# Rounding and remainder of the softmax reciprocals on GpSimd instead of VectorE

### What is the reference?

```python
xn = _modulate(_layernorm(x, ln1_w, ln1_b), shift_a, scale_a)     # shift, scale = t_emb @ wt_attn + bt_attn
q, k, v = (heads(xn @ w + b) for w, b in ((wq, bq), (wk, bk), (wv, bv)))
attn = jax.nn.softmax(einsum('bhqd,bhkd->bhqk', q, k) / sqrt(hd), axis=-1)
out = einsum('bhqk,bhkd->bhqd', attn, v)
x = x + (out @ wo + bo)
xn = _modulate(_layernorm(x, ln2_w, ln2_b), shift_f, scale_f)     # from wt_ffn, bt_ffn
return x + (gelu(xn @ w1 + b1) @ w2 + b2)
```

### What was edited?

VectorE keeps the reciprocal; GpSimd does the rounding copy and the subtraction, one slot later in its own program, after its share of the probability tiles and before it adds the two halves of the same group's output. The wait that protects the tile moves with them.

```diff
                 def reciprocals(bb, g):
                     for i in range(2):
                         wait(dve, sum_landed[i], DMA * (8 * bb + 2 * g + 2))
-                    wait(dve, recip_row_landed, 2 * DMA * (NG * bb + g))
+                    wait(dve, recip_done, NG * bb + g)
                     dve.reciprocal(recips[:, 0, :], sums[:]).then_inc(recip_full, 1)
-                    wait(dve, recip_full, NG * bb + g + 1)
-                    dve.tensor_copy(r(recips[:, 1, :]), recips[:, 0, :]).then_inc(recip_hi, 1)
-                    wait(dve, recip_hi, NG * bb + g + 1)
-                    dve.tensor_tensor(r(recips[:, 2, :]), recips[:, 0, :], recips[:, 1, :],
-                                      ALU.subtract).then_inc(recip_done, 1)
...
+                def split_recips(bb, g):
+                    wait(pool, recip_full, NG * bb + g + 1)
+                    wait(pool, recip_row_landed, 2 * DMA * (NG * bb + g))
+                    pool.tensor_copy(r(recips[:, 1, :]), recips[:, 0, :]).then_inc(recip_hi, 1)
+                    wait(pool, recip_hi, NG * bb + g + 1)
+                    pool.tensor_tensor(r(recips[:, 2, :]), recips[:, 0, :], recips[:, 1, :],
+                                       ALU.subtract).then_inc(recip_done, 1)
...
                     for tau in range(64):
                         split_probabilities(b, live, tau)
+                        if tau - 1 in RECIP_AT and RECIP_AT[tau - 1][0] in live:
+                            rel, g = RECIP_AT[tau - 1]
+                            split_recips(b + rel, g)
                         if tau in ADD_HALVES_AT and ADD_HALVES_AT[tau][0] in live:
...
                 split_probabilities(NB, {-1}, 0)
+                split_recips(NB - 1, NG - 1)
                 add_halves(NB - 1, NG - 1)
```

### What does the profiler show before the change?

How to read it: one execution, slowest core, us unless ns; L and a number is a source line. 1 busy time by engine, 2 the same in 40 slices (tenths; PEclk the granted TensorE clock), 3 DMA queues, 4 the chain that set the end, 5 groups by cost and what they waited for, 6 DMA issues and landing times.

```text
span 484.8 us, 7667 instructions; the slowest of 8 cores (477.4 to 484.8 us)
## 1 busy us (share of the span) xinstructions
PE 444.4 (92%) x1926; PEld 326.1 (67%) x1926; DVE 320.3 (66%) x504; ACT 253.5 (52%) x456; POOL 142.6 (29%) x113
## 2 busy tenths in 40 slices
PE   5876999998899998899996968999998999999997
PEld 4255167776577766677762636788887888888885
DVE  2351469989898987879889884745538665433433
ACT  0353128888788878587787836532213533333310
POOL 5158002451231346635456332131068000000000
PEclk9799599999899999899999879999999999999999
DMA  7778162343406163341513130652121244233102
GB/s 196 239 192 284 45 149 81 78 90 84 94 17 145 29 140 114 79 99 34 133 25 110 33 90 12 185 175 89 49 81 45 95 167 173 88 102 116 43 2 87
DMA packets 28538, 49.57 MB, mean 102 GB/s; under 512 B 6608, under 2 KB 6736, under 8 KB 28496
## 3 DMA queue, kind: packets, MB, share of 16 engines
q1 hardware_dynamic: 28496, 49.08, 36.1%
HBM read 29.92 MB, written 2.10 MB: 66 GB/s over the span
## 4 chain that ended last, share of the span: by engine, by line
PE 71%; DVE 11%; issue 6%; DMA 5%; ACT 4%; SPq 2%; DVEq 0%; ACTq 0%
PE ps L605 17%; PE ps L499 17%; PE ps L530 6%; PE ps L443 5%; PE ps L395 5%; PE ps L521 4%; PE ps L481 4%; PE ps L417 4%; PE ps L483 4%; DMA stack<-staging 3%; PE ps L453 3%; DVE p_lo L872 3%; DVE neg_max L911 2%; DMA wt_raw_attn<-wt_attn 2%; SPq L1202 1%
## 5 line engine op out<-in xcount | busy, mean ns | idle before, releaser
L1070 POOL TENSOR_TENSOR p_lo<-p_full,p_hi 128x512 fp32r<-128x512 f32 x48 | 69.2, 1443 | 151.3 <-ACT p_full L745 150.7
L911 DVE TENSOR_REDUCE neg_max<-ps 128x1 f32<-128x512 f32 x128 | 86.4, 682 | 32.2 <-PE ps L530 31.8
L738 ACT ACTIVATE p_hi<-ps 128x512 fp32r<-128x512 f32 x128 | 77.0, 602 | 36.8 <-PE ps L521 36.0
L605 PE MATMUL ps<-w_ring,p_hi 128*128 128x512 f32 x384 | 92.0, 389 | 1.3 <-DVE p_hi L1006 1.3
L605 PEld LDWEIGHTS ps<-w_ring,p_hi 128*128 128x128 f32 x384 | 72.0, 188 | 16.7 <-issue 1.7
L745 ACT ACTIVATE p_full<-ps 128x512 f32<-128x512 f32 x128 | 76.4, 597 | 0.0
L872 DVE TENSOR_TENSOR p_lo<-p_full,p_hi 128x512 fp32r<-128x512 f32 x80 | 66.3, 830 | 4.7 <-ACT p_full L745 4.6
L530 PE MATMUL ps<-stack 96*128 96x512 f32 x128 | 54.8, 433 | 9.0 <-DMA stack<-staging 4.9
L481 PE MATMUL ps<-p_hi,v_op 128*65 128x512 f32 x128 | 53.7, 420 | 9.1 <-DVE p_lo L872 7.3
L1004 DVE CAST p_hi<-p_full 128x512 fp32r<-128x512 f32 x32 | 15.6, 487 | 63.5 <-PE ps L605 59.6
L521 PE MATMUL ps<-stack 97*128 97x512 f32 x128 | 53.6, 419 | 1.1 <-DMA stack<-rows 0.6
(11 more groups left out here) (125 smaller groups left out, 551.8 us busy)
## 6 DMA issues: line engine op xcount, KB each, us to landing
raw<-w SPq DMA_DIRECT2D x64, 256.0 KB, 2.8
stack<-staging SPq DMA_DIRECT2D x96, 128.0 KB, 2.4
halves<-u_sb SPq DMA_DIRECT2D x56, 64.0 KB, 2.0
wt_raw_attn<-wt_attn SPq DMA_DIRECT2D x4, 512.0 KB, 10.4
wt_raw_ffn<-wt_ffn SPq DMA_DIRECT2D x4, 512.0 KB, 16.2
xz<-x_part SPq DMA_DIRECT2D x2, 1024.0 KB, 6.1
xz<-x_part SPq DMA_DIRECT2D x2, 512.0 KB, 5.7
w_raw_k<-wk SPq DMA_DIRECT2D x2, 512.0 KB, 13.0
```

What stands on the lines that cost most here:

```text
L605: last = pe.matmul(ACC[q][:], r(hid[:, 2 * (i % 2) + a, q * P:(q + 1) * P]), r(w2_ring[:, i % FRING, d, :]), start=(c == 0 and j == 0), st ...
L738: act.activation(r(p_hi[:, tau % 4, :]), ST[tau % 2][:], ACT.Exp, scale=SCALE)
L911: dve.tensor_reduce(neg_max[:, h // 2 % 2, h % 2, s:s + 1], S[tau % 2][:], AX.X, ALU.max, negate=True).then_inc(max_done, 1)
L1070: pool.tensor_tensor(r(p_lo[:, kt, :]), p_full[:, kt, :], p_hi[:, kt, :], ALU.subtract).then_inc(split_pool, 1)
```

### How long did it take before?

| what | value |
|---|---|
| median of three runs | 487.53 us |
| the profiled execution's own time | 486.31 us |
| span of its slowest core (core 1) | 484.8 us |
| spans of the eight cores | 477.4 to 484.8 us |
| TensorE (PE) busy | 444.4 us, 92% |
| VectorE (DVE) busy | 320.3 us, 66%, 504 instructions |
| ScalarE (ACT) busy | 253.5 us, 52% |
| GpSimd (POOL) busy | 142.6 us, 29%, 113 instructions |
| chain of work that ended last | PE 71%, DVE 11%, issue 6%, DMA 5%, ACT 4% |

### What happened to the run time?

Run time stayed within half a per cent, down by 0.32%.

The changed kernel takes 485.30 us (median of 20 runs), the kernel before 486.94 us (20 runs beside them). The ratio is 0.9968 with a 95% interval of 0.9953 to 0.9983, so 1.6 us are gained, about half of the 3 us that the sum gave. The medians are of all runs; the ratios leave out those in which the cores of a die ran at a lower clock.

The account below looks back on a forecast made before the run. TensorE's fixed matmul order was taken to be held only now and then by late VectorE results; 1.7 us, some 1.0 us and a few tenths made about 3 us off 487.5, so 484.5 us, range 481.0 to 488.0.

Parts of the forecast that it names:

- the 3 us that the sum gave: Attention stage, all eight head groups: 1.7 us, some 1.0 us and a few tenths, about 3 us of 487.5.
- the small operations were long because they waited for GpSimd: VectorE's rounding copy and subtraction per head group: medians 830 and 669 ns, long because they wait; shortest 174 and 183 ns.
- the first of them, early in the second pass: First of two groups with copies in the chain that ended last: gives back its 1.7 us TensorE stall.
- Part may come back, since the next VectorE subtraction can meet the same GpSimd operation: VectorE after the change: part of the gain may be lost at its next subtraction; no separate size given.
- the second of them, at the end of the second pass: Second of two groups with copies in the chain that ended last: gives back some 1.0 us.
- the other six groups: Head groups outside the chain's long pieces: a few tenths of a us in all, where slack takes the rest.
- two small operations on GpSimd cost little: GpSimd, 142.6 us of work in 484.8: two more operations delay the sum of halves by under a microsecond.
- the feared block of 1 us for each of eight groups: Slower case: GpSimd, waiting for the reciprocal, hands over its next probability tile late and blocks VectorE longer; 495.5 us.

### Why was the prediction right, and where its sum was wrong?

The predicted 484.5 us and the measured 485.3 us agree, and the time stayed within 1%, the likeliest outcome; that the sum came so near was luck. The main cause of the outcome is that VectorE no longer waits for GpSimd in the two small instructions, and that the transfer queue is released sooner. Together this gains 5.7 us, of which 3.6 us are lost in one place, where a VectorE subtraction now waits 5.6 to 5.8 us for a row of GpSimd operations. The figures are means of the eight cores' traces, cut at the starts of the 128 full exponentials (slots 0 to 127; the second pass begins at 64). Some 0.6 of the 5.7 us is TensorE's granted clock (1.00 is full speed), which fell to half for a while in slots 24 to 43 on six cores before and on none after; in two later runs, whose program is the same up to there, it fell on three and on five cores, so that a part of this is chance. With the one group of that place left on VectorE the kernel took 481.42 us, ratio 0.9913; with all groups on GpSimd, but the four bias additions beside them moved to later slots, it took 481.89 us, ratio 0.9928. Both runs take the loss away, by either half of what makes it.

- That the small operations were long because they waited for GpSimd was right. The same copy and remainder, still on VectorE but in the first pass put two slots later, between two GpSimd operations, took 0.17 and 0.18 us instead of 0.83 and 0.67 (the medians before), and slots 24 to 43 took 33.5 us on the cores with a granted clock of 1.00, where the change takes 33.4 us and the kernel before 35.6 us. That kernel also released the denominators' transfer sooner, but this alone left the stretch at 35.6 us.
- Two groups had their copy among the long pieces of the chain that ended last. That the first of them, early in the second pass, would give back a TensorE stall of 1.7 us failed, and it is the step that was most wrong. The stall went, but it had stood on three of the eight cores only. The chain showed the copy of this group as a long piece, but behind it stood a dense row of GpSimd work. Once the two small instructions were gone from VectorE, GpSimd ran six operations without a gap on six cores, and VectorE's next subtraction of a probability tile lasted 5.6 to 5.8 us instead of 0.68. TensorE stood for 3.0 to 3.8 us behind it, and the stretch lost 3.6 us instead of gaining 1.7. "Part may come back, since the next VectorE subtraction can meet the same GpSimd operation" named the mechanism, but priced it at one operation; it was four behind the one it met.
- That the second of them, at the end of the second pass, would give 1.0 us failed in the same way: slots 120 to 126 gained 0.1 us, and a rounding of weights behind it, 0.42 us alone, took 4.2 us on five cores, and the remainder of an activation tile 3.0 us on the other three.
- That the other six groups would give a few tenths, because slack takes the rest, was mis-sized: 2.8 us in slots 24 to 43, 1.4 in 56 to 67 and 1.5 in 104 to 119. The chain's long pieces did not show where VectorE had slack; its busy share of a stretch does. It was busy for 95% of slots 24 to 43 and 93% of 104 to 119, where what it gave up was gained, and for 88% of 44 to 55 and 80% of 80 to 103, where next to nothing was gained. That the 1.5 us are VectorE's waits is argued from this and from the sooner transfer, which alone gained nothing there; no run tried the second pass by itself. Part of the gain was not VectorE at all: the transfer queue waited for the remainder before it could issue the next denominators. Releasing this transfer at the reciprocal, with nothing else changed, took 483.95 us, ratio 0.9942, and gained 1.4 us in slots 56 to 67. How the change's own 1.4 us there divide between the two causes stays open: both overlap.
- That two small operations on GpSimd cost little was right for GpSimd (1.5 us more busy time, medians of 0.20 and 0.25 us), and the feared block of 1 us for each of eight groups did not come; what came was one block of 5 us, on a VectorE subtraction instead of a GpSimd tile.

So the sum of 3 us was near the measured 1.6 us because two errors offset one another: the gains were nearly twice as large as the sum and lay at other groups, and the two groups that the chain had named gave nothing or lost.

### What carries over to other kernels?

When two engines block each other, an operation taken off one of them can move every later meeting of the two: look in the timeline for the next instructions that will collide, and for rows of the other engine's work without a gap, not only at the wait that goes. Whether an engine has slack is read from its busy share of each stretch: here nearly all that VectorE gave up counted at 93 and 95%, and hardly anything at 80 and 88%. A short instruction with a long duration is first a question of when it runs: two slots later, it cost a quarter, on its old engine. Before moving work to free a wait, see also which in-order queue waits for its last result, and whether that wait needs the last result at all: here it needed only the reciprocal.

### What did the runs show of the hardware?

A VectorE instruction can wait through several GpSimd operations, not only the one that runs. The subtraction of two 128x512 tiles took 0.68 us alone, 1.71 us when it met one GpSimd operation, and 5.61 us when it met a row of them; GpSimd's operations in this row kept their 1.25 to 1.28 us, while in the run with one group left on VectorE, where the engines took turns, they took up to 1.74 us. VectorE's row maximum, which reads PSUM, took 0.69 us under a running GpSimd operation and 0.68 us without one. The Trainium skill, in "SBUF — State Buffer", section "Who interferes with whom", states that a VectorE instruction with two SBUF inputs contends with a GpSimd instruction that reads SBUF. The same page of the Trainium skill, section "Summary: rules for kernel authors", states that of such a pair the second to issue blocks until the first has finished. The traces agree that the pair blocks (1.71 us instead of 0.68); the 5.61 us differ from "until the first finishes", and here the measurement decides. What decides whether the two take turns or one keeps the other out, no run here shows: in the long wait VectorE's subtraction began 0.13 us before the running GpSimd operation ended (194.78, and 193.63 + 1.28 = 194.91), and 0.3 us before on the other five cores. That alone does not decide it: on core 3 of the kernel before one began 0.14 us before such an end, with three more GpSimd operations following without a gap, and took 0.69 us.
